# A graph layer's sort on VectorE: weights set aside by a product with a one in PSUM

**Profile.** The page is one execution under the profiler, slowest core; times in us unless marked ns, Lnnn a source line. Parts: engine busy times, 40 slices in busy tenths (PEclk is TensorE's granted clock), DMA queues, the critical chain, the costliest instruction groups (busy, mean ns, idle before and its releaser), DMA issues.

```text
span 1929.8 us, 24194 instructions
## 1 busy us (share of the span) xinstructions
PE 1628.8 (84%) x3744; PEld 689.5 (36%) x3745; DVE 1095.7 (57%) x4158; ACT 547.6 (28%) x1193; POOL 1102.6 (57%) x1102
## 2 busy tenths in 40 slices
PE   7999397988888978888899878898987888788996
PEld 3444143333333423333344333333433333333342
DVE  8996374554556746666659656565323222224775
ACT  7773011211121212111212112121113334334332
POOL 0004506766766766776631676767666666667860
PEclk9999698979989978988899988888898899899888
DMA  9888636668888865788864667777766666666553
GB/s 318 285 287 278 211 126 191 173 199 253 279 256 262 284 181 168 211 265 263 261 206 133 175 195 211 220 215 227 208 182 172 176 179 175 172 182 176 167 181 100
DMA packets 171538, 405.40 MB, mean 210 GB/s; under 512 B 33666, under 2 KB 52386, under 8 KB 171170
## 3 DMA queue, kind: packets, MB, share of 16 engines
q0 software_dynamic: 81920, 268.50, 47.5%
q1 hardware_dynamic: 57794, 77.60, 12.0%
q10 hardware_dynamic: 31680, 57.69, 9.4%
HBM read 347.08 MB, written 63.96 MB: 213 GB/s over the span
## 4 chain that ended last, share of the span: by engine, by line
PE 61%; DVE 17%; issue 13%; another core or an unknown queue 4%; DMA 2%; POOL 2%; ACT 1%; POOLq 0%; SPq 0%; DVEq 0%; ACTq 0%
PE psum L1481 47%; PE psum L1338 6%; PE psum L1513 4%; DVE rows L994 3%; DVE rows L1085 3%; DVE rows L982 3%; DMA rows<-h_rows,rows 2%; DVE rows L984 2%; DVE rows L988 2%; DVE rows L978 2%; POOL rows L662 2%; PE psum L1350 1%; PE psum L1354 1%; PE psum L1447 0%
## 5 line engine op out<-in xcount | busy, mean ns | idle before, releaser
L662 POOL DMA_INDIRECT rows<-h_rows,rows x1024 | 1045.6, 1021 | 756.1 <-issue 260.3
L1481 PE MATMUL psum<-rows 128*128 x2552 | 1256.4, 645 | 232.8 <-issue 176.0
L1481 PEld LDWEIGHTS psum<-rows 128*128 128x128 f32 x2552 | 500.1, 204 | 943.9 <-issue 941.1
L1085 DVE SCALAR_TENSOR_TENSOR rows<-row_q,rows 128x128 f32<-128x128 f32 x1276 | 424.0, 350 | 444.9 <-PE psum L1481 234.9
L1338 PE MATMUL psum<-rows 128*128 128x512 f32 x512 | 229.7, 604 | 30.8 <-issue 28.2
L805 ACT ACTIVATE rows<-psum 128x512 f32<-128x512 f32 x104 | 62.1, 597 | 526.7 <-PE psum L1481 354.2
L994 DVE COPY_PREDICATED rows<-rows 128x256 f32<-128x256 int32 x392 | 173.1, 442 | 14.2 <-DVE rows L988 9.4
L803 ACT ACTIVATE rows<-psum 128x512 f32<-128x512 f32 x88 | 52.5, 597 | 385.3 <-PE psum L1481 276.6
L787 ACT ACTIVATE psum<-rows 128x512 f32<-128x512 f32 x256 | 153.7, 601 | 8.3 <-ACT rows L803 0.3
L1338 PEld LDWEIGHTS psum<-rows 128*128 128x128 f32 x512 | 97.3, 194 | 146.4 <-issue 146.2
L984 DVE TENSOR_TENSOR rows<-rows 128x128 f32<-128x128 f32 x392 | 111.8, 285 | 30.7 <-DVE rows L982 15.3
(11 more groups left out here) (172 smaller groups left out, 604.7 us busy)
## 6 DMA issues: line engine op xcount, KB each, us to landing
summed_rows<-rows ACTq DMA_DIRECT2D x88, 256.0 KB
rows<-summed_rows ACTq DMA_DIRECT2D x88, 256.0 KB
rows<-in_x_blocks SPq DMA_DIRECT2D x32, 512.0 KB, 4.7
rows<-in_x SPq DMA_DIRECT2D x16, 1024.0 KB, 6.5
h_rows<-rows SPq DMA_DIRECT2D x64, 256.0 KB
rows<-h_rows,rows POOLq DMA_INDIRECT x1024
rows<-in_x ACTq DMA_DIRECT2D x44, 256.0 KB
out<-rows SPq DMA_DIRECT2D x4, 2816.0 KB, 10.5
```

The lines of the kernel that those rows point to most:

```text
L662: pool.indirect_dma_start(into[:, (c + 1) % n_slots, :], None, h_dram, bass.IndirectOffsetOnAxis(ap=dst_i[g][:, i:i + 1], axis=0),).then_i ...
L1085: dve.scalar_tensor_tensor(spread[:, slot % SR, :], row_q[:, :], step_rows[g][:, i:i + 1], step_weights[g][:, i:i + 1].to_broadcast([P, P] ...
L1481: pe.matmul(banks[:, bass.ds(pe.snap(tile_wanted) % AGG, 1), :].rearrange("p t f -> p (t f)"), spread[:, slot % SR, :], landed_in[:, bass. ...
```

**Old kernel.**

| what | before |
|---|---|
| time, median of 3 runs | 1925.92 us (1923.71 to 1930.88) |
| the profiled execution's own time | 1931.5 us |
| its span | 1929.8 us |
| busy: PE, DVE, ACT, POOL | 1628.8, 1095.7, 547.6, 1102.6 us |
| chain that ended last, whole span | PE 61%, DVE 17%, issue 13% |
| chain from 420 to 1380 us | step products (L1481) 56.5%, issue 13.9%, builds (L1085) 4.5%, gathers on POOL (L662) 2.8%, copies of weights (L982) 2.7% |
| chain, whole span, transposes of the sort (L1350, L1354) | 1% each |
| idle of PE before L1481 | 232.8 us, of it "issue" 176.0 us |
| idle of POOL before L662 | 756.1 us, of it "issue" 260.3 us |

**Task.**

```python
# x (8192, 512); 131072 edges src, dst, edge_weight; as called here, row = src, col = dst, vals = edge_weight
h = einsum('nf,ef->ne', layernorm(x), weight)
x = x + segment_sum(vals[:, None] * h[col], row, num_segments=8192)
...
# a small network of seven layers on a few features of marked rows; its two answers are added as one-hots
x = x + ffn(layernorm(x))
```

**Change tried.** In parts two to four the stage's copy of the weights becomes a product of the weights with a column of ones that lies in PSUM, broadcast over 256 columns, unless the weights are themselves just turned into PSUM. The column takes bank 5, and the two sums of the sort's last step move from banks 4 and 5 to 6 and 7. The one-hots of slots get a second operation (add 0) and an accumulated sum that nothing reads.

```diff
+        in_slots = sb("in_slots", [P, T])
...
-        ROW_BANK, SHARE_BANK = 4, 5
+        ROW_BANK, SHARE_BANK = 6, 7
+        ONE_BANK = 5
...
+        one_column = bank(ONE_BANK)[:, 0:1]
...
+            step(dve.memset(one_column, 1.0))
...
-                        dve.tensor_copy(weights[1 - now], weights_now).then_inc(s_sort[g], 1)
+                        if g == 0 or weights_now is turned_weights:
+                            dve.tensor_copy(weights[1 - now], weights_now).then_inc(s_sort[g], 1)
+                        else:
+                            dve.tensor_tensor(weights[1 - now], weights_now, one_column.to_broadcast([P, NC]), ALU.mult
+                                              ).then_inc(s_sort[g], 1)
...
-                return dve.tensor_scalar(hots[:, i, :], iota_n[:, 1:GS + 1], slot_of[:, n:n + 1], None, ALU.is_equal)
+                return dve.tensor_scalar(hots[:, i, :], iota_n[:, 1:GS + 1], slot_of[:, n:n + 1], 0.0, ALU.is_equal, ALU.add,
+                                         accum_out=in_slots[:, n:n + 1])
```

**Predicted.** No engine was taken as full: TensorE's step products lead a stop-and-go walk, waiting for gathers that wait for slots and GpSimd. 1925.9 - 15 (gathers) + 4 (VectorE's stages 3, one-hots 1) gave 1915 us, between 1893 and 1934.

**Outcome.** New time over old: 1.0074, so slower.

The kernel after took 1942.71 us (median of 24 runs, 1931.15 to 1958.86), the kernel before 1929.93 us beside it (24 runs, 1913.8 to 1942.8): ratio 1.0074, 95% interval 1.0051 to 1.0096, or 14 us slower (10 to 19).

What follows compares the result with a forecast made beforehand.

Steps and rivals of the forecast that it cites:

- freer gathers: In the walk over sorted edges: gathers on GpSimd, freed of the copies' delay, give at most about 20 us, 15 taken.
- VectorE's longer stages: In the sort: 294 products at 0.33 us for copies at 0.20 add about 38 us to VectorE, 3 us charged.
- the summed one-hots: They lie beside TensorE's layers, but the first sixteen stand on the chain: 1 us charged.
- lie beside TensorE's layers: Claim that the summed one-hots, except the first sixteen, are off the chain; 1 us charged in all.
- I take the copies ... as the cause: SBUF-to-SBUF copies lengthen gathers beside the sort by some 65 ns, on about 605 gathers 39 us of GpSimd.
- The pace: In the sort stages: a product reading PSUM holds VectorE 0.33 us from start to start, a copy 0.20.
- Most of this hides: VectorE catches up at 0.8 us a step, under a product's pace, so of its 38 us only 3 are charged.
- The way to the other side: VectorE, late after each turn, hands half its 38 us to TensorE's products, gathers gain nothing: 1945 us; slower given 0.14.

**Why the prediction was wrong.**

Forecast was 1915 us, 11 us faster: 15 us gained by freer gathers, 3 us lost to VectorE's longer stages, 1 us to the summed one-hots. Measured were 14 us lost (10 to 19). The main cause of the loss is the part that was charged least: **the sums on the one-hots, 9.6 us (5.0 to 14.5) when they alone were put into the kernel before.** The product with the other lines of the change, alone, cost 3.7 us (-1.2 to 8.3). Of the 25 us between forecast and measurement, the one-hots make about 9, the gathers' gain that did not come about 10, and VectorE's longer stages about 6; the last two are estimates from a kernel in which each product ran twice.

- *The one-hots, charged 1 us.* The step that failed was that they "lie beside TensorE's layers", with only the first sixteen on the chain; no row of a summed one-hot stood behind the charge. With sums on the later 48 alone, which that step took to be free, the kernel was 8.2 us slower (2.7 to 13.4), and in the profile of the kernel after the chain runs through two sets of sixteen of them behind the walk, 5.82 us each. With sums on the first sixteen alone it was 4.7 us slower (-0.4 to 9.9).
- *How the sums cost this stays open.* Two ways are seen, and neither is shown to be the cause. The first is in the walk: from the first one-hot to the last step product the four profiles with sums there took 32.4 to 35.2 us, and three without took 24.4 to 26.2, but three others without took 31.9 to 53.2. The second is a meeting with GpSimd, which from the end of the gathers normalises 64 tiles in operations of 0.78 us (the median in the kernel before). While it does, a small operation of VectorE can stand for many of them: 8.70 us in the profile of the kernel with the sums alone, behind which TensorE waited 5.2 us, and 24.23 us, all of 32 such operations, in another. But such waits, over 3 us, are in three of ten profiles, one of them of a kernel with no sum at all, and the profile of the kernel after has none. With the normalising held back until later, the kernel with sums took 4.6 us less than the one without, not 9.6 us more; yet the first way is in these two profiles too (32.9 against 24.7 us, before the normalising began), and the later normalising met other operations of VectorE and cost the plain kernel 9.4 us.
- *The gathers, charged 15 us of gain.* The step that failed was "I take the copies ... as the cause" of the 65 ns by which a gather is longer beside the sort. Over most of the sort a gather took 1.040 to 1.053 us in the six kernels with the copies and 1.028 to 1.031 us in the three with products that read PSUM. That is about 12 ns of the 65, or 7 us of GpSimd in place of 39, and by the doubled product about 5 us at the end. Beside a copy a gather took 1.159 us and beside the product 1.008 us, but beside the maximum or the predicated copy of a stage, with no copy or product, it took 1.00 us before and 1.19 after: much of the delay is found again beside operations that the change leaves. (What ran beside a gather was counted; what held it is not shown.)
- *VectorE's longer stages, charged 3 us.* The pace was right: 0.33 us from start to start where the copy had 0.20, and 34.5 us more busy time. "Most of this hides" was right too, and only the size was off: running the product twice added 22 us for another 97 us on VectorE, so near a quarter reaches the end, and at that rate 38 us would cost about 9 (an estimate).
- *The way to the other side* was priced at 1945 us, near the 1942.71 measured, but for the wrong reason, so this is luck: it gave all to VectorE's stages in the sort, which with the product alone cost 3.7 us net.

That the gathers matter was right, and one run shows it best: with the column of ones in SBUF in place of PSUM, at the same 416 ns, a gather took 1.108 us and the kernel stood 16 us above the kernel before. The Trainium skill ("SBUF — State Buffer", "Who interferes with whom") says that copies in the mode that uses both ports and GpSimd shut each other out, whoever comes first, and that the form of tensor_scalar that writes a sum does not enter that mode. This case agrees on both: a gather took 1.159 us beside a copy and 1.008 us beside the product, and the plain one-hots took from 181 to 794 ns, those with sums 425 to 439. So a summed one-hot is longer by itself (0.36 against 0.19 us from start to start), but was not drawn out further beside GpSimd. The Trainium skill, in the same section, has an operation with two inputs in SBUF contend with an instruction of GpSimd that reads SBUF, and infers that it does not stop the writing of descriptors. Here gathers, which read their row numbers from SBUF, took 1.292 us beside the product with both inputs in SBUF: that agrees with the first, and the second does not spare a gather.

**What to carry to other kernels.**

Try the parts of a change alone when they have nothing to do with each other: here the afterthought cost more than the main part (9.6 and 3.7 us). Do not call an operation free because it lies beside another engine's work: look at the chain with the operation as it will be. Where one engine is slowed beside another, do not give the whole surplus to one of the neighbour's operations: with the copies gone, much of the delay was found beside the operations behind them. And where a mechanism has been moved out of the way, look in the profiles of both kernels for where it went.

**What the runs showed of the hardware.**

An operation of VectorE of 16 columns took 24.23 us and ended with the last of 32 operations of GpSimd that ran 24.00 us without a gap. The Trainium skill ("SBUF — State Buffer", "Who interferes with whom") says that whoever comes first holds the shared ports for one whole instruction; here the wait went over 32 of them. It was seen in single executions: waits over 3 us are in three of ten profiles. And an operand's place alone, one column in SBUF in place of PSUM at the same duration, moved the kernel by 12 us; with it a gather of another engine went from 1.028 to 1.108 us.
